# Self-attention re-cut into slots of a head pair, with 32-bit scores and one V evacuation per group

## What was changed

Stage a goes by slots of a head pair (8 per sequence) where it went by slots of a head (16). Q and K are kept as one 32-bit tile `qk` (Q scaled on the way) where they were split in high and low parts. A score product is one 32-bit matmul where it was three; the four of a pair alternate between head 0 (partitions 0 to 63) and head 1 (64 to 127). The bias of the exponential comes straight from the negated maximum, so one small VectorE operation per head goes. V is evacuated once per group of four heads, where it was by halves for three groups. Each engine's order inside the slot is new, and work on older heads is one or two pairs behind. `cbh` and `cbl`, which lay inside `qkh` and `qkl`, have tiles of their own.

```diff
-qkh, qkl = sb("qkh", [P, 2, 512], F32R), sb("qkl", [P, 2, 512], F32R)
+qk = sb("qk", [P, 2, 512])
 def a_qk_act(act, i, use):
-    act.activation(qkh[:, i % 2, :], pj[:, :], ACT.Copy).then_inc(pj_hi, 1)
+    act.activation(qk[:, i % 2, 0:S], pj[:, 0:S], ACT.Copy, scale=SCALE).then_inc(pj_hi, 1)
 def a_qk_dve(dve, i, use):
-    dve.tensor_tensor(qkl[:, i % 2, :], pj[:, :], f(qkh[:, i % 2, :]), ALU.subtract).then_inc(pj_free, 1)
+    dve.tensor_copy(qk[:, i % 2, S:2 * S], pj[:, S:2 * S]).then_inc(pj_free, 1)
 # a_slot_pe, the scores
-for q in range(2):
-    last = mm3(pe, sc[h % 2][:, q * S:(q + 1) * S],
-               (qkh[r, p % 2, qs], qkl[r, p % 2, qs]),
-               (qkh[r, p % 2, S:2 * S], qkl[r, p % 2, S:2 * S]), True, True)
+for q in range(2):
+    for j in range(2):
+        r = slice(D * j, D * j + D)
+        last = pe.matmul(sc[j][:, q * S:(q + 1) * S], qk[r, i % 2, q * P:(q + 1) * P],
+                         qk[r, i % 2, S:2 * S], start=True, stop=True)
 # the order on TensorE in slot i
-transposes of head h-2; scores of h; product with V of h-3; LN turn (h = 8) or
-Q, K of the next pair (even h); output projection (odd h); V tile
+turn(0) of pair i-1; scores of pair i; Q, K of pair i+1; LN turn (i = 4); turn(1) of i-1;
+V tiles (A_TILES[i]); weigh(0) of i-1; output projection of pair i-2; weigh(1) of i-1
 # ScalarE in slot i
+split(0) of i-1; the two copies of halves of i-2; exponential(0); split(1) of i-1;
+Q; LN high part (i = 6); exponential(1); V group
 # VectorE in slot i
-dve.tensor_scalar(nbias[:, m, 0:2], nmax[:, m, 0:2], SCALE, None, ALU.mult).then_inc(a_nb, 1)
+reciprocal(1) of i-1; V group; maximum(0); two sums of halves of i-2; rest(0) of i-1;
+reciprocal(0); maximum(1); rest(1) of i-1; K; layer norm (i = 2, 3, 4, 6)
 # GpSimd in slot i
+normalise(1) of i-1; split of pair i-2; normalise(0); low weights, layer norm, bias, W1 split
```

More of the change, by code:

```diff
@@ L49 @@
 LAYER_USES = 2 * QK_USES + B
[L52 to L59, removed]
+A_TILES = {7: [(0, 0)], 0: [(0, 1)], 1: [(1, 0)], 2: [(1, 1)], 3: [(2, 0), (2, 1)], 5: [(3, 0)], 6: [(3, 1)]}
+A_GROUP = {0: 0, 2: 1, 3: 2, 6: 3}
+VUSES = 5
+V_OF = [1, 2, 3, 5]
+LN_USE = 4
+LAYER_VUSES = 2 * VUSES * B
 O_AT = 0
@@ L87, in build @@
             pass
-        qkh, qkl = sb("qkh", [P, 2, 512], F32R), sb("qkl", [P, 2, 512], F32R)
+        qk = sb("qk", [P, 2, 512])
+        oth, otl = sb("oth", [P, 2, S], F32R), sb("otl", [P, 2, S], F32R)
         vhl = sb("vhl", [P, 2, 2, 4, 128], F32R)
@@ L91, in build @@
         bq = sb("bq", [P, 2, S])
-        kbk = sb("kbk", [P, 2, 2 * KP])
         part = sb("part", [P, S])
         otr = sb("otr", [P, 2, S])
-        oth, otl = sb("oth", [P, 2, S], F32R), sb("otl", [P, 2, S], F32R)
+        kbk = sb("kbk", [P, 2, 2 * KP])
+        cbh, cbl = sb("cbh", [P, 2, KP], F32R), sb("cbl", [P, 2, KP], F32R)
         cTh, cTl = sb("cTh", [P, 2, CW], F32R), sb("cTl", [P, 2, CW], F32R)
@@ L266, in __init__ @@
                 if ln_stage == 0:
-                    self.vuses = keep(l * LAYER_VUSES + b * A_VUSES + 2)
+                    self.vuses = keep(l * LAYER_VUSES + b * VUSES + 1)
                 if ln_stage == 1:
                     self.pairs2 = keep(self.t * H)
-                    self.vuses = keep(l * LAYER_VUSES + A_VUSES * B + b * B_VUSES + 1)
+                    self.vuses = keep(l * LAYER_VUSES + VUSES * B + b * VUSES + 1)
                     self.contexts = keep(l * B + b)
                 if ln_stage == 2:
-                    self.vuses = keep(l * LAYER_VUSES + LAYER_VUSES + 2)
+                    self.vuses = keep(l * LAYER_VUSES + LAYER_VUSES + 1)
         def xs(b):
@@ L350, in split_half @@
                 last.then_inc(w_lo, 1)
-        LOW_SLOT = {0: 0, 1: 1, 3: 2, 4: 3, 6: 4, 7: 5, 9: 6, 10: 7}
+        LOW_SLOT = {0: (0, 1), 1: (2, 3), 3: (4, 5), 4: (6, 7)}
         def low_half(i):
@@ L393, in build @@
         vb = pv[1]
[L395 to L418, removed]
+        def a_v_pe(pe, g, kt, use, ln):
+            if kt == 0:
+                pe.wait_ge(v_free, use - 1 + GIVEN)
+                pe.wait_ge(ln_hT, ln + GIVEN)
+            for c in range(2):
+                w = V_AT[g] + c * 256
+                last = mm3(pe, vb[:, kt * 256:(kt + 1) * 256],
+                           (hTh[:, c, kt * P:(kt + 1) * P], hTl[:, c, kt * P:(kt + 1) * P]),
+                           cols(W0, w, w + 256), c == 0, c == 1)
+            if kt == 1:
+                last.then_inc(v_full, 1)
@@ L419, in a_v_act, with v_parts, a_v_dve @@
+        def v_parts(g):
+            return (vhl[:, g % 2, :, :, 0:D], vhl[:, g % 2, :, :, D:2 * D],
+                    vb[:, :].rearrange("p (k h d) -> p k h d", k=2, h=4))
+        def a_v_act(act, g, use):
+            hi, lo, src = v_parts(g)
             act.wait_ge(v_full, use)
             act.activation(hi, src, ACT.Copy).then_inc(v_hi, 1)
-        def a_v_dve(dve, v, use):
-            hi, lo, src = v_parts(v)
+        def a_v_dve(dve, g, use):
+            hi, lo, src = v_parts(g)
             dve.wait_ge(v_hi, use)
@@ L425, in a_v_dve, with __init__ @@
             dve.tensor_tensor(lo, src, f(hi), ALU.subtract).then_inc(v_free, 1)
[L432 to L439, removed]
+        class Slot:
+            def __init__(self, a, i, mode):
+                self.new = mode != "tail"
+                self.old = lambda k: i - k >= 0 or mode != "first"
+                self.was = lambda k: self.old(k) and (self.new or i - k < 0)
+                self.pair = lambda k: a.pairs + (i - k) + 1
+                self.head = lambda k, j: a.heads + 2 * (i - k) + j + 1
@@ L440, in a_slot_pe, with turn @@
+        def a_slot_pe(pe, a, i, mode):
+            s = Slot(a, i, mode)
+            def turn(j):
+                pe.wait_ge(a_nm, s.head(1, j))
+                if s.old(2):
+                    pe.wait_ge(a_pl, s.head(2, j))
                 for kt in range(2):
                     for q in range(2):
-                        last = pe.transpose(pt[m][:, kt * S + q * P:kt * S + (q + 1) * P],
-                                            prob[:, m, q * S + kt * P:q * S + (kt + 1) * P], ident[:, :])
+                        last = pe.transpose(pt[j][:, kt * S + q * P:kt * S + (q + 1) * P],
+                                            prob[:, j, q * S + kt * P:q * S + (kt + 1) * P], ident[:, :])
@@ L457, in a_slot_pe, with weigh @@
[L457 to L463, removed]
+            def weigh(j):
+                hh = 2 * ((i - 1) % NPAIR) + j
                 for kt in range(2):
                     v = vhl[:, (hh // 4) % 2, kt, hh % 4, :]
[L466 to L477, removed]
+                    o = pv[0][:, j * S:(j + 1) * S]
@@ new lines, in weigh @@
+                    pe.matmul(o, v, pth[:, j, kt * S:(kt + 1) * S], start=kt == 0, stop=False)
+                    last = pe.matmul(o, v, ptl[:, j, kt * S:(kt + 1) * S], start=False, stop=kt == 1)
+                return last
+            if s.was(1):
+                turn(0)
+            if s.new:
+                pe.wait_ge(pj_free, a.uses + i + GIVEN)
+                if s.old(1):
+                    pe.wait_ge(a_ex, s.head(1, 1))
+                for q in range(2):
[3 more added lines that the diff above has]
+                                         qk[r, i % 2, S:2 * S], start=True, stop=True)
+                        if q == 1:
+                            last.then_inc(a_sc, 1)
@@ new lines, in a_slot_pe @@
+            if s.new and not (i == 7 and mode == "last"):
+                a_qk_pe(pe, (i + 1) % NPAIR, a.uses + i + 1, a.lns + (2 if i == 7 else 1))
+            if s.new and i == 4:
+                ln_turn(pe, a.vuses + LN_USE, a.lns + 1, vb, v_full, v_free)
+            if s.was(1):
+                turn(1)
+            if s.new and not (i == 7 and mode == "last"):
+                for g, kt in A_TILES.get(i, []):
+                    a_v_pe(pe, g, kt, a.vuses + V_OF[g] + (VUSES if i == 7 else 0), a.lns + (2 if i == 7 else 1))
@@ L478, in a_slot_pe @@
+            if s.was(1):
+                pe.wait_ge(a_pl, s.head(1, 0))
+                pe.wait_ge(v_free, a.vuses + V_OF[((i - 1) % NPAIR) // 2] - (VUSES if i < 1 else 0) + GIVEN)
+                if s.old(2):
+                    pe.wait_ge(a_ot, s.head(2, 1))
+                weigh(0)
+            if s.was(2):
+                p = (i - 2) % NPAIR
+                pe.wait_ge(a_ol, s.pair(2))
                 if p == 0 and mode != "first":
@@ L485, in a_slot_pe @@
                 last.then_inc(a_op, 1)
-            if mode == "last" and h == 15:
+            if s.was(1):
+                pe.wait_ge(a_pl, s.head(1, 1))
+                weigh(1).then_inc(a_pv, 1)
+            if mode == "last" and i == 7:
                 pe.wait_ge(w_lo, a.l * PER_LAYER + NA_HIGH + NA_LOW + 3)
@@ L490, in a_slot_pe @@
                 b_qk_pe(pe, 0, a.uses + NPAIR, a.lns + 2, 0)
[L491 to L510, removed]
-                b_qk_act(act, 0, a.uses)
[L512 to L528, removed]
```

(240 more changed lines are left out.)

12 lines of the change are left out of this document (removed).

## What the kernel has to compute

```python
def _mha(q, k, v):
    attn = jax.nn.softmax(jnp.einsum('bhqd,bhkd->bhqk', q, k) * SCALE, axis=-1)
    out = jnp.einsum('bhqk,bhkd->bhqd', attn, v)
    b, h, n, d = out.shape
    return out.transpose(0, 2, 1, 3).reshape(b, n, h * d)
for i in range(DEPTH):                                   # DEPTH = 4
    h = _ln(x, ln1_g[i], ln1_b[i])                       # x: (8, 256, 256)
    qkv = h @ w_qkv[i]
    q, k, v = jnp.split(qkv, 3, axis=-1)                 # 16 heads of 64
    sa = _mha(_heads(q), _heads(k), _heads(v)) @ w_sa_o[i] + b_sa_o[i]
    x = sa + x
    ...
```

## Where the time went without the edit

| what | value |
|---|---|
| median of 3 runs | 3570.23 us (3565.0 to 3573.66) |
| the profiled execution | 3573.55 us, span 3571.7 us |
| busy share of the span: TensorE / its weight loads | 95% / 89% |
| busy share: VectorE, ScalarE, GpSimd | 78%, 64%, 61% |
| granted TensorE clock, mean | 0.983 |
| chain that ended last | TensorE 77%, issue 8%, VectorE 7%, GpSimd 4%, ScalarE 3% |
| stage a, 300 to 360 us: TensorE, VectorE, ScalarE, GpSimd busy | 59.00, 49.32, 39.66, 35.90 us |
| stage a, 420 to 480 us: the same | 56.95, 50.38, 38.72, 36.07 us |
| other operations of a head in stage a, mean of one | low part 681 ns, sum of halves 416 ns, reciprocal 162 ns (VectorE); high part 599 ns, reading a sum of exponentials 196 ns (ScalarE) |
| operations of a head pair in stage a, mean of one | Q and K evacuation 597 ns (ScalarE) and 689 ns (VectorE); split of the pair 616 and 738 ns (GpSimd) |

### Its profile

The page is one execution under the profiler, slowest core; times in us unless marked ns, Lnnn a source line. Parts: engine busy times, 40 slices in busy tenths (PEclk is TensorE's granted clock), DMA queues, the critical chain, the costliest instruction groups (busy, mean ns, idle before and its releaser), DMA issues.

```text
span 3571.7 us, 87590 instructions
## 1 busy us (share of the span) xinstructions
PE 3402.6 (95%) x26106; PEld 3183.3 (89%) x26106; DVE 2780.6 (78%) x6731; ACT 2294.7 (64%) x7542; POOL 2172.2 (61%) x2686
## 2 busy tenths in 40 slices
PE   8999999989999999999999999999999999999888
PEld 7988889988898889988889889999898988998877
DVE  7888878866888878865888887875688887886677
ACT  6666668844666658853666666873566666884455
POOL 6566567765665657765665666776656656776311
PEclk9999999999999999999999999999999999999999
DMA  2000000000000000000000000000100000000100
GB/s 95 7 12 6 12 13 18 18 7 24 19 6 12 6 13 19 18 13 6 31 12 6 12 7 19 18 18 1 36 7 12 6 12 13 18 18 13 66 12 12
DMA packets 20724, 59.73 MB, mean 17 GB/s; under 512 B 3120, under 2 KB 7216, under 8 KB 20528
## 3 DMA queue, kind: packets, MB, share of 16 engines
q1 hardware_dynamic: 18656, 55.75, 4.7%
q10 hardware_dynamic: 1872, 1.62, 0.2%
HBM read 55.26 MB, written 2.10 MB: 16 GB/s over the span
## 4 chain that ended last, share of the span: by engine, by line
PE 77%; issue 8%; DVE 7%; POOL 4%; ACT 3%; POOLq 0%; DMA 0%; DVEq 0%; ACTq 0%; SPq 0%
PE sc L232 6%; PE pj L234 6%; PE pj L233 5%; PE pt L442 5%; PE pj L232 5%; PE pv L466 5%; PE po L232 4%; PE sc L716 4%; PE po L233 4%; PE po L234 4%; PE sc L233 4%; PE sc L234 4%; PE pt L703 3%; PE pv L467 3%; PE pv L234 2%
## 5 line engine op out<-in xcount | busy, mean ns | idle before, releaser
L615 POOL TENSOR_TENSOR prob<-prob,psums 128x512 f32<-128x512 f32 x512 | 533.2, 1041 | 685.3 <-DVE psums L542 685.1
L518 ACT ACTIVATE prob<-sc,nbias 128x256 f32<-128x256 f32 x1024 | 477.0, 471 | 193.8 <-DVE nbias L559 187.7
L509 ACT ACTIVATE part<-pv 64x256 f32<-64x256 f32 x512 | 194.2, 379 | 385.0 <-PE pv L467 383.2
L606 POOL TENSOR_TENSOR otl<-otr,oth 128x256 fp32r<-128x256 f32 x512 | 391.4, 764 | 40.1
L556 DVE TENSOR_REDUCE nmax<-sc 128x2 f32<-128x512 f32 x512 | 351.9, 687 | 53.1 <-PE sc L234 49.6
L563 DVE TENSOR_TENSOR ptl<-pt,pth 128x512 fp32r<-128x512 f32 x512 | 348.8, 681 | 10.5 <-ACT pth L502 10.4
L232 PE MATMUL sc<-qkh 64*128 64x256 f32 x1024 | 340.8, 333 | 14.9 <-issue 14.3
L603 POOL TENSOR_TENSOR oth<-otr,tiny 128x256 fp32r<-128x256 f32 x512 | 315.7, 617 | 28.0 <-DVE otr L572 17.7
L466 PE MATMUL pv<-pth,vhl 128*128 128x256 f32 x1024 | 319.2, 334 | 13.3 <-DVE otr L572 10.7
L781 ACT ACTIVATE prob<-sc,nmax 128x77 f32<-128x77 f32 x1024 | 318.9, 324 | 17.5 <-DVE nmax L809 11.4
L232 PE MATMUL pj<-hTh,w0h 128*128 128x256 f32 x1028 | 301.7, 293 | 28.2 <-DVE hTl L329 28.2
(11 more groups left out here) (230 smaller groups left out, 12970.7 us busy)
## 6 DMA issues: line engine op xcount, KB each, us to landing
staged<-in_wts SPq DMA_DIRECT2D x83, 512.0 KB, 3.3
landed<-in_wts SPq DMA_DIRECT2D x11, 512.0 KB, 6.6
out_y<-otr SPq DMA_DIRECT2D x8, 256.0 KB, 2.1
xres<-in_x SPq DMA_DIRECT2D x1, 1792.0 KB, 12.1
brow<-in_rows ACTq DMA_DIRECT2D x4, 384.0 KB, 4.0
prob<-in_wts SPq DMA_DIRECT2D x2, 512.0 KB, 3.6
prob<-in_ctx_t SPq DMA_DIRECT2D x1, 312.0 KB, 5.8
brow<-in_ctx_t SPq DMA_DIRECT2D x1, 312.0 KB, 6.9
```

The source lines that it names most:

```text
L518: last = act.activation(prob[:, m, q * S:(q + 1) * S], sc[m][:, q * S:(q + 1) * S], ACT.Exp, bias=nbias[:, m, q:q + 1], scale=SCALE, accum ...
L606: pool.tensor_tensor(otl[:, m, :], otr[:, m, :], f(oth[:, m, :]), ALU.subtract)\
L615: pool.tensor_tensor(v, v, rsum[:, (h - 1) % 2, 0:2].unsqueeze(2).to_broadcast([P, 2, S]), ALU.mult).then_inc(a_nm, 1)
```

## Expected

The prediction took TensorE to bound the kernel in stage a: 3570 us, less 190 for overlapping score matmuls, plus 40 of waits from the shorter lag, gives 3420 us, range 3345 to 3590.

## Timing with the edit

Run time went down by 5.4%.

The kernel after the change takes 3377.43 us (median of 4 runs, 3373.3 to 3379.06) against 3569.77 us before on the same chip: ratio 0.946, 95% interval 0.9444 to 0.9476, so 192 us less. The span of the profiled execution is 3377.2 us.

What follows compares the result with a forecast made beforehand.

Steps and rivals of the forecast that it cites:

- TensorE bounds self-attention: Stage a: TensorE busy almost without a gap, 6.87 us per head pair; the change replaces 1.80 us of score matmuls.
- The overlap of the two halves: Stage a scores: two heads side by side in row halves, 0.75 us less per pair, 190 us; held 3 in 4.
- The price of a 32-bit matmul: Stage a scores, priced from stage b: about 0.42 us per 256 columns, 1.67 us for four one behind the other.
- The shorter lag: Stage a, from scores to next scores: little slack, so waits of 0.1 to 0.2 us per pair, 40 us added.
- The way to the other side: Stage a: halves do not overlap, scores cost as before, waits add some 0.3 us per pair: about 3650 us; slower 0.20.

## Afterwards

### Why the prediction was right, and where it was off

**The main cause.** The gain comes from the two row halves of the array working at the same time on the scores of the two heads of a pair. With both heads' score matmuls on the same 64 rows, and everything else of the new kernel kept, the time was 3571.63 us, that of the kernel before (ratio 1.0005, 0.9995 to 1.0014); with the heads in different halves it is 3377.43 us. These 194 us are as large as the whole 192 us. Two other parts of the change, told below, stand beside it and cancel: the 32-bit type costs about 75 us, the new slots bring up to 74.5 us. The kernel before did not have the overlap: the scores of its two heads stood in different slots, 3.4 us apart, with other matmuls of all 128 rows between them. Putting both heads in one half puts them on the same partitions too, so the runs do not tell the rows of the array from the partitions that they read.

**TensorE bounds self-attention, and the scores are what changes on it: right.** The time in which TensorE's work of a pair of heads comes back fell from 6.87 to 6.14 us and the run of score matmuls from 1.80 to 1.06 us; the prediction had 0.84 us and a gap of 0.2 us to the next matmul for the new run, 190 us in all over the 256 pairs, and 256 x 0.74 us is 189 us.

**The overlap of the two halves, held for likely (3 in 4) without a row that showed it: right.** Two records of score matmuls begin within 50 ns in the new kernel, one does when both heads are in the same half. The measured total alone would not have shown it: the stated range, 3345 to 3590 us, also holds the kernel without overlap, 3571.63 us. The Trainium skill (TensorEngine Tiling (Array Packing), Key Properties) says that different tiles can execute in parallel; the trace agrees, with a run of 1.06 us against 1.92 us.

**The price of a 32-bit matmul, taken from cross-attention by its columns: right.** It gave 1.67 us for four in a row; with both heads in one half the run was 1.92 us with its gap of 0.2 us. By itself the type is a loss: with both heads in one half the 32-bit scores took 3572 us and three fp32r matmuls per product 3496 us, both in the new slots. That loss of 75 us cancels what the new slots (a pair per slot, the new orders, one V evacuation per group) bring without overlap, 74.5 us, so that the overlap alone stands in the result. With the halves overlapping, three fp32r matmuls per product took 3355 us, less than the 3377 us of the change, and there the overlap is worth 141 us. The kernels with three fp32r matmuls leave out the low parts and their evacuation, so their times are bounds and not those of a complete kernel.

**The shorter lag, 40 us of waits: the term that was mis-sized.** Work on older heads follows sooner in the new order, and the prediction added 0.1 to 0.2 us per pair in which TensorE would wait for the other engines. The waits of TensorE that the new order could touch were 64.6 us before and 68.4 us after, 4 us more. The prediction counted only waits that would come, in slots with layer norm or a V split; those on GpSimd's normalisation and split did grow by 33 us. It overlooked waits that would go: 28.2 us before for the low part of the layer norm ahead of Q and K, 4.2 us after. In the old order VectorE made this part in the slot of head 14, in which TensorE also comes to the next sequence's Q and K; in the new one it makes it in the slot of pair 6, and TensorE comes to them in that of pair 7. The forecast of 3420 us lies 43 us above the measured time, and 36 us of that are this term by these waits. The waits outside of them fell by 5 us, so that all together are 1 us less than before; about 2 us no row here assigns.

**The way to the other side, 3650 us: not reached even without the overlap.** It put waits of 0.3 us per pair, 77 us, on top of unchanged scores. With both heads in one half the kernel took 3571.63 us. The scores cost somewhat more than before there (1.92 against 1.80 us per pair), and the added waits did not come: all of TensorE's waits sum to 142.2 us, under the 160.8 us of the kernel before. A slower TensorE leaves the other engines more time: for the normalisation it waited 13.3 us there and 35.9 us in the kernel with overlap.

**Alternation of the heads, a part of the change, did not shorten the run of the 32-bit scores.** With the two matmuls of head 0 ahead of those of head 1 the score run was 1.07 us, against 1.06 us, and the kernel took 3386.28 us, ratio 0.9483 (0.9465 to 0.9501) against 0.946 (0.9444 to 0.9476). Part of these 9 us goes with the mean granted clock, which was some 0.0035 lower there: the kernel before took 3577.21 us at 0.980 and 3565.6 us at 0.986. Whether the order costs the rest stays open. With three fp32r matmuls per product the order did matter: 0.90 us alternating, 1.24 us head after head, 3355 against 3410 us.

### What to carry to other kernels

Where matmuls contract over 64 rows, put those of the lower and of the upper half in one run, alternating, as this kernel does (here to different PSUM tiles and with no 128-row matmul between them; no run varied these two). The kernel before had them in separate slots and paid for each half alone. Whether a gain comes from it is tested in one line: point both at the same half and keep all else. And when an order changes, sum the waits that go as well as those that come, on the engine that bounds.

### What the runs showed of the hardware

The halves meet even when they are not neighbours in the program. With two 32-bit matmuls of head 0 (four records) ahead of those of head 1, two records began within the first 50 ns; with both heads in one half only one does, and there the next follows after about 0.21 us (1.92 us less the gap, for eight). The records do not name the head; it follows from these numbers that the second was head 1's, and that it began ahead of matmuls of head 0 that stand before it. The reach is limited: with six fp32r matmuls of head 0 ahead of six of head 1, the first 0.3 us of the run held two starts, 0.2 us apart, before two came together, and the run was 1.24 us against 0.90 us alternating and 1.61 us in one half. The Trainium skill (TensorE: Matmul & The Clock Gate, Part 3, The mechanism) says that matmuls start in the order of the program; for the two row halves these runs differ from it, and the measurement decides.

On 64 rows and 256 columns, at a granted clock of 1.00, a 32-bit matmul took about 0.43 us (two records of 0.21 us), a matmul of fp32r parts 0.118 us. Three parts are thus 0.35 us, less than the one 32-bit matmul that replaces them.
